# Inverses by row tiles, variance in halves, cubes on GpSimd and products of zeros in the attention of a vision transformer block

**Profiler page.** How to read it: one execution, slowest core, us unless ns; L and a number is a source line. 1 busy time by engine, 2 the same in 40 slices (tenths; PEclk the granted TensorE clock), 3 DMA queues, 4 the chain that set the end, 5 groups by cost and what they waited for, 6 DMA issues and landing times.

```text
span 112.9 us, 1907 instructions; the slowest of 8 cores (110.3 to 112.9 us)
## 1 busy us (share of the span) xinstructions
PE 101.8 (90%) x668; PEld 87.2 (77%) x668; DVE 70.6 (62%) x188; ACT 68.1 (60%) x149; POOL 18.1 (16%) x25
## 2 busy tenths in 40 slices
PE   6899999983499999999947999999999999999980
PEld 2367677652368558699936999999999999999970
DVE  0239549983045503341688989999989998944451
ACT  5300168499544115531999988899989889736400
POOL 1200000000920006437397001200000000000000
PEclk9999999999555555899995899999999999999999
DMA  3999999999999810000000000000000000000002
GB/s 83 129 268 265 293 274 288 321 334 339 354 354 348 328 70 6 0 0 0 0 0 0 6 0 0 0 0 6 0 0 3 0 0 0 6 0 3 0 12 98
DMA packets 3937, 11.82 MB, mean 105 GB/s; under 512 B 904, under 2 KB 2136, under 8 KB 3416
## 3 DMA queue, kind: packets, MB, share of 16 engines
q1 hardware_dynamic: 3784, 11.65, 33.5%
q10 hardware_dynamic: 144, 0.05, 0.2%
HBM read 11.39 MB, written 0.31 MB: 104 GB/s over the span
## 4 chain that ended last, share of the span: by engine, by line
PE 80%; ACT 11%; DMA 3%; DVE 2%; issue 2%; ACTq 0%
PE ps L414 24%; PE ps L623 22%; PE ps L441 6%; PE ps L565 3%; PE ps L576 3%; PE ps L549 3%; ACT w_hi L701 3%; DMA xl_raw<-xl 3%; PE ps L475 2%; PE ps L602 2%; PE ps L408 2%; PE ps L462 2%; PE ps L505 2%; PE ps L481 2%; ACT gel L822 2%
## 5 line engine op out<-in xcount | busy, mean ns | idle before, releaser
L822 ACT ACTIVATE gel<-u,b_sb 128x304 f32<-128x304 f32 x32 | 17.5, 547 | 7.6 <-DVE u L1032 7.4
L1032 DVE TENSOR_TENSOR u<-ps,r_bc 128x304 f32<-128x304 f32 x32 | 15.0, 472 | 8.4 <-PE ps L623 4.4
L623 PE MATMUL ps<-x_hi,w_hi 128*128 128x304 f32 x64 | 19.8, 310 | 0.4 <-ACT x_hi L808 0.2
L414 PE MATMUL ps<-g_hi,w_hi 128*128 128x304 f32 x64 | 20.1, 314 | 0.0
L414 PE MATMUL ps<-g_lo,w_hi 128*128 128x304 f32 x64 | 19.6, 306 | 0.0
L414 PE MATMUL ps<-g_hi,w_lo 128*128 128x304 f32 x64 | 19.6, 306 | 0.0
L623 PE MATMUL ps<-x_hi,w_lo 128*128 128x304 f32 x64 | 19.4, 304 | 0.0
L701 ACT ACTIVATE w_hi<-w_raw 128x512 fp32r<-128x512 f32 x32 | 19.4, 615 | 0.0
L623 PE MATMUL ps<-x_lo,w_hi 128*128 128x304 f32 x64 | 19.3, 304 | 0.0
L1113 DVE TENSOR_TENSOR g_lo<-gel,g_hi 128x304 fp32r<-128x304 f32 x32 | 16.3, 509 | 2.6 <-ACT g_hi L826 2.6
L1140 POOL TENSOR_TENSOR w_lo<-w_raw,w_hi 128x512 fp32r<-128x512 f32 x9 | 11.6, 1299 | 37.6 <-ACT w_hi L701 37.5
(11 more groups left out here) (126 smaller groups left out, 126.0 us busy)
## 6 DMA issues: line engine op xcount, KB each, us to landing
w_raw<-w_pieces SPq DMA_DIRECT2D x3, 2048.0 KB, 22.0
w_raw<-w_pieces SPq DMA_DIRECT2D x6, 256.0 KB, 9.1
xl_raw<-xl SPq DMA_DIRECT2D x5, 272.0 KB, 6.7
w_raw<-w_pieces SPq DMA_DIRECT2D x1, 1024.0 KB, 11.0
w_raw<-w_pieces SPq DMA_DIRECT2D x1, 512.0 KB, 8.7
out<-out_sb SPq DMA_DIRECT2D x2, 152.0 KB, 1.8
xl_raw<-xl SPq DMA_DIRECT2D x1, 144.0 KB, 3.3
xl_raw<-xl SPq DMA_DIRECT2D x1, 128.0 KB, 3.0
```

The lines of the kernel that those rows point to most:

```text
L414: mm = pe.matmul(dst, a, b, start=(first and n == 0), stop=(last and n == 2))
L623: mm = pe.matmul(ps[:, HID_BANKS[m % HBUF], 0:TOK], w, x[:, k, :], start=(start and n == parts[0]), stop=(stop and n == parts[-1]))
L822: act.activation(gel[:, m % GBUF, :], u[:, m % UBUF, :], ACT.Gelu, bias=b1_sb[:, m:m + 1]).then_inc(gelu_ok, 1)
L1032: dve.tensor_tensor(u[:, m % UBUF, :], ps[:, HID_BANKS[m % HBUF], 0:TOK], r_bc[:, :], ALU.mult).then_inc(u_ok, 1)
```

**Starting point.**

| what | value |
|---|---|
| time, median of 3 runs | 115.17 us (113.86 to 115.23) |
| the profiled execution | 114.75 us, span 112.9 us on its slowest core |
| spans of the eight cores | 110.3 to 112.9 us |
| mean granted TensorE clock of the cores | 0.909 to 0.939 |
| PE busy | 101.8 us, 90% of the span |
| DVE, ACT, POOL busy | 70.6, 68.1 and 18.1 us |
| chain that ended last | PE 80%, ACT 11%, DMA 3% |
| cubes of the queries on DVE (L987), two of 128x304 | 0.86 us together |
| sum of the same shape on POOL (L1153), two | 1.63 us together |

**Computes.**

```python
h = patches @ W_lin.T + b_lin                      # then class tokens and positions
x = layernorm(h)
q, k, v = split_heads(x @ w_qkv.T)                 # 16 heads of 16
q = norm(norm(relu(q) + EPS) ** 3); k = norm(norm(relu(k) + EPS) ** 3)
kv = einsum('bhnd,bhne->bhde', k, v)
z = 1.0 / (einsum('bhnd,bhd->bhn', q, k.sum(axis=2)) + EPS)
out = einsum('bhnd,bhde,bhn->bhne', q, kv, z)      # linear attention
out = out + depthwise_conv3(out) + b_dwc
h = h + out @ w_proj.T + b_proj
x = layernorm(h)
y = sum over e of gelu(x @ w1[e] + b1[e]) @ w2[e] + b2[e]     # every token, all 8 experts
h = h + y * norm_g                                 # norm_g from the top gate
```

**Modification.**

- The masked copies of the inverses on ScalarE (`own_inverses`) go. TensorE spreads each image's 16 rows from their own row tile, 3, 3 and 2 images for the three tiles, two slices each, into three other PSUM banks; the denominators share one bank.
- Denominators of a tile are made ahead of the next tile's key-value product.
- The cubes of the queries and the normalising of the last tile's keys go from VectorE to GpSimd.
- The variance of the first layernorm is accumulated from the two squared slices, without their sum; keys begin with the first half.
- The token mean, which was collected in parts of the attention and the feed-forward part, is finished right behind the projection (`mean_of_tokens`, three fp32 products of 304 columns); most pixel products of it run ahead of the keys.
- The identity product that put the tokens under the projection goes; VectorE adds them to the result of the projection (`hc2`), ScalarE copies that to `x_hi` and squares it, VectorE takes `x_lo`.
- The load of the Gelu table moves ahead of the squares of the queries, and ScalarE makes 14 `w_hi` pieces (3, 3, 4, 4) ahead of the feed-forward loop instead of 6; GpSimd makes 12 `w_lo` pieces instead of 9.
- Products of zeros (`keep_clock`): eleven of 304 columns are new between the steps of the attention; of those ahead of the patch slices two are left of four, and the four ahead of the keys go.
- Weights and pixels of the patch product load in separate transfers.

The diff, cut to its core:

```diff
@@ -83,19 +83,18 @@
-WARM = {"start": 7, "slices": 4, "tokens": 4}
...
-HI_AFTER = {"values": 3, "outputs": 2, "norm": 1}
-POOL_LO = 9
-POOL_FIRST = 5
+WARM = {"start": 7, "slices": 2}
...
+HI_AFTER = {"values": 3, "middle0": 3, "outputs": 4, "norm": 4}
+POOL_LO = 12
+POOL_FIRST = 8
 LO_LATE = 4
-MEAN_AT = 6
 RESIDUAL_AT = (8, 10)
...
 GATE_AT = MT - 4
+GROUPS = 4
 GATE_STEPS = 14
-GROUPS = 4
...
@@ -214,18 +212,19 @@
         K_BANKS = (4, 5, 6)
-        V_BANKS = (4, 0, 1)
+        V_BANKS = (4, 7, 0)
         ps_q = ps[:, 0:2, 0:TOK]
...
-        DEN_BANKS = (4, 5, 6)
-        O_BANKS = ((2, 7), (4, 5), (2, 7))
-        ps_proj = ps[:, 0:2, 0:TOK]
...
+        DEN_BANK = 1
+        INVERSE_BANK0 = 4
+        O_BANKS = ((2, 7), (0, 6), (2, 7))
+        ps_proj = ps[:, 4:6, 0:TOK]
...
@@ -366,12 +364,24 @@
         def _(sp):
-            for i in range(PKT):
-                if i == 0:
-                    sp.dma_start(xl_raw[:, i, PTOK:], xl[:, i, PTOK:]).then_inc(ld_x[i], 16)
-                    sp.dma_start(xl_raw[:, i, 0:PTOK], xl[:, i, 0:PTOK]).then_inc(ld_pix0, 16)
-                else:
-                    sp.dma_start(xl_raw[:, i, :], xl[:, i, :]).then_inc(ld_x[i], 16)
+            def patch_weights(i):
+                sp.dma_start(xl_raw[:, i, PTOK:], xl[:, i, PTOK:]).then_inc(ld_lin[i], 16)
...
+            def pixels(i):
+                sp.dma_start(xl_raw[:, i, 0:PTOK], xl[:, i, 0:PTOK]).then_inc(ld_pix[i], 16)
...
+            patch_weights(0)
+            pixels(0)
+            patch_weights(1)
+            pixels(1)
+            patch_weights(2)
+            pixels(2)
+            patch_weights(3)
+            patch_weights(4)
+            pixels(3)
+            patch_weights(5)
+            pixels(4)
+            pixels(5)
             keys, values = (w_pieces[:, 0:KT, i * D:i * D + D] for i in range(2))
...
@@ -421,11 +431,22 @@
-            def variance(dst, done):
...
+            def variance(dst, k, first, last):
...
+                if first:
+                    pe.matmul(dst, zeros(TT), zeros(NT), start=True, stop=False, skip_group_check=True)
                 for t in range(NT):
-                    mm = pe.matmul(dst[:, t:t + 1], sq[:, 0, toks[t]], mean_w[:, 0:1], start=True, stop=True)
-                mm.then_inc(done, 1)
+                    mm = pe.matmul(dst[:, t:t + 1], sq[:, k, toks[t]], mean_w[:, 0:1],
+                                   start=False, stop=last, skip_group_check=True)
+                return mm
...
+            def mean_of_pixels(slices):
...
+                for k in slices:
+                    g = 32 * (k % GROUPS)
+                    mm = pe.matmul(by_image(ps_m[g:g + 32, :])[:, :, 2:SEQ], lin_sum[:, k:k + 1].to_broadcast([128, 32]),
+                                   by_image(xl_raw[:, k, 0:PTOK]), start=False, stop=False, skip_group_check=True)
+                return mm
...
@@ -444,36 +464,32 @@
-                    pe.wait_ge(ones_ok, 1)
+                    pe.wait_ge(ones_ok, 2)
                     pe.wait_ge(table_sums, 2 * KT)
...
-            def group_rows(n):
...
-                g = n % GROUPS
-                return ps[32 * g:32 * g + 32, 3, 0:TOK]
...
-            def mean_of_pixels(slices):
...
-                for k in slices:
-                    pe.matmul(by_image(group_rows(k))[:, :, 2:SEQ], lin_share[:, k:k + 1].to_broadcast([128, 32]),
-                              by_image(xl_raw[:, k, 0:PTOK]), start=False, stop=False, skip_group_check=True)
...
-            def mean_of_projection():
...
-                pe.wait_ge(proj_share_ok, 1)
-                for k in range(KT):
-                    mm = pe.matmul(group_rows(PKT + k), proj_share[:, k:k + 1].to_broadcast([128, 32]),
-                                   conv[:, k, :], start=False, stop=True, skip_group_check=True)
-                mm.then_inc(mean_ps, 1)
+                    pe.matmul(ps_m, zeros(128), zeros(TOK), start=True, stop=False, skip_group_check=True)
+                    mean_of_pixels([0])
...
+            def mean_of_tokens():
...
+                pe.wait_ge(mean_ok, 1)
+                pe.matmul(ps_m, group_w[:, :], mean_sb[:, :], start=True, stop=False, skip_group_check=True)
+                for k in range(KT):
+                    mm = pe.matmul(ps_m, proj_sum[:, k:k + 1].to_broadcast([128, 128]), conv[:, k, :],
+                                   start=False, stop=(k == KT - 1), skip_group_check=True)
+                mm.then_inc(m_ps, 1)
...
+            def key_half(t, k):
...
+                return pe.matmul(ps[0:TT, K_BANKS[t], 0:D], hc_flat[:, k, toks[t]], w_raw[:, k, 0:D],
+                                 start=(k == 0), stop=(k == KT - 1))
...
                 for k in range(KT):
-                    mm = pe.matmul(ps[0:TT, K_BANKS[t], 0:D], hc_flat[:, k, toks[t]], w_raw[:, k, 0:D],
-                                   start=(k == 0), stop=(k == KT - 1))
+                    mm = key_half(t, k)
                 mm.then_inc(k_ps, 1)
...
@@ -482,16 +498,18 @@
-            keep_clock(WARM["tokens"], bank=7)
-            pe.matmul(ps_m, zeros(128), zeros(TOK), start=True, stop=False, skip_group_check=True)
+            mean_of_pixels(range(1, 5))
             pe.wait_ge(ld_k, 16)
-            pe.wait_ge(hc_ok, KT)
-            keys(0)
...
+            pe.wait_ge(hc_ok, 1)
+            key_half(0, 0)
+            pe.wait_ge(fixed_mean_ok, 1)
+            pe.wait_ge(sq_ok, 1)
+            variance(ps_var1, 0, True, False)
+            pe.wait_ge(sq_ok, KT)
+            variance(ps_var1, 1, False, True).then_inc(var_ps, 1)
+            key_half(0, 1).then_inc(k_ps, 1)
             pe.wait_ge(sq_sum, 1)
-            pe.wait_ge(fixed_mean_ok, 1)
-            variance(ps_var1, var_ps)
-            pe.matmul(ps_s, mean_w[:, :], sq[:, 0, :], start=True, stop=True).then_inc(s_ps, 1)
+            pe.matmul(ps_s, mean_w[:, :], sq_both[:, :], start=True, stop=True).then_inc(s_ps, 1)
             keys(1)
...
@@ -542,12 +560,13 @@
-                pe.wait_ge(z_ok, t + 1)
+                pe.wait_ge(z_inv_ok, t + 1)
                 pe.wait_ge(ld_rows, ALL_ROWS)
-                _, inverse = denominators(t)
-                for k in range(KT):
-                    mm = pe.matmul(inverse[:, k, :], head_rows[0:DEN_ROWS[t], k * 128:k * 128 + 128],
-                                   z_own[0:DEN_ROWS[t], t, 0:TI - SKIP[t], :], start=True, stop=True)
+                for k in range(KT):
+                    for i in range(TI - SKIP[t]):
+                        part = slice(i * ROW_TILE, i * ROW_TILE + HEADS)
+                        mm = pe.matmul(inverses(t)[:, i, k, :], head_rows[part, k * 128:k * 128 + 128], z_inv[part, t, :],
+                                       start=True, stop=True)
                 mm.then_inc(z_ps, 1)
...
@@ -555,6 +574,8 @@
                     pe.wait_ge(kvp_sb, 2)
+                if t == 1:
+                    pe.wait_ge(kvp_sb, NT)
                 if t == 2:
...
@@ -579,31 +600,33 @@
             kv_product(0)
+            pe.wait_ge(s_ok, 1)
+            values(1)
             pe.wait_ge(q_pos_ok, 1)
-            values(1)
-            pe.wait_ge(q_pos_ok, KT)
             values(2)
+            denominator_products(0)
             kv_product(1)
-            denominator_products(0)
+            spread_inverses(0)
             kv_product(2)
-            spread_inverses(0)
+            keep_clock(4)
             denominator_products(1)
-            pe.wait_ge(lin_share_ok, 1)
-            mean_of_pixels(range(0, GROUPS))
             outputs(0)
+            keep_clock(3)
             spread_inverses(1)
             denominator_products(2)
+            keep_clock(4)
             outputs(1)
-            mean_of_pixels(range(GROUPS, PKT))
             spread_inverses(2)
...
-            pe.wait_ge(v_ok, NT)
+            mean_of_pixels([5]).then_inc(mean_ps, 1)
+            outputs(2)
...
+            pe.wait_ge(proj_c_ok, KT)
             for k in range(KT):
-                pe.matmul(ps_proj[:, k, :], ident, hc_flat[:, k, :], start=True, stop=False, skip_group_check=True)
-            outputs(2)
-            pe.wait_ge(proj_c_ok, KT)
-            projection(0, 1, False)
+                pe.matmul(ps_proj[:, k, :], zeros(128), zeros(TOK), start=True, stop=False, skip_group_check=True)
+            projection(0, 0, False)
+            projection(1, 1, False)
             projection(2, 2, True)
+            mean_of_tokens()
...
@@ -636,35 +659,29 @@
                 hidden_part(0, 0, range(0, 2), start=True)
-                mean_of_projection()
                 pe.wait_ge(x2_lo, 1)
...
                 hidden_part(0, 1, range(0, 2))
-                weights_ready(1)
-                hidden_part(1, 0, range(3), start=True)
                 pe.wait_ge(x2_lo, 2)
                 hidden_part(0, 1, range(2, 3), stop=True).then_inc(hid_ps, 1)
-                hidden_part(1, 1, range(3), stop=True).then_inc(hid_ps, 1)
...
-            weights_ready(2)
```

(150 more changed lines are left out.)

**Predicted.** Where the change acts, TensorE and what it waits for were taken to bound the kernel. The terms 4 + 3 - 1 + 2 + 2.8 gave 10.8, less 1.3 for new waits 9.5: from 115.2 to 105.7 us, range 102.3 to 109.3.

**After the run.** The edit saved 9.9% of the run time.

| | before | after |
|---|---|---|
| median time | 115.08 us (113.86 to 115.23, 4 runs) | 105.0 us (103.09 to 106.97, 4 runs) |
| ratio | 1 | 0.901, 95% interval 0.889 to 0.914 |
| the profiled execution, its span | 114.75 us, 112.9 us | 103.09 us, 101.0 us |
| spans of the eight cores | 110.3 to 112.9 us | 97.8 to 101.0 us |
| mean granted clock of the cores | 0.909 to 0.939 | 0.983 to 1.0 |

The ratio is worth 11.4 us, to about 103.7 us; the median of all four executions lies above that, because the ratio leaves out the two slower ones (106.11 and 106.97 us), in which two and four cores had clocks of 0.967 and lower.

A forecast was written before the change was run, and what follows sets the result against it.

The forecast's parts named there:

- First inverses: Start of the first spread in the attention: without masked copies on ScalarE it moves from 29.8 to near 25.5 us, 4 us.
- TensorE's list and the clock: Attention to projection: removed products about 3 us, additions minus 1 us, full clock 2 us (half of 3 to 4).
- the zeros and the lost wait: From 32 us to the projection: if these hold full clock, 3 to 4 us come off; half of it taken.
- The token mean behind the projection: Three products behind the projection: 2 to 4 us at either clock, from 1.38 us of one at half speed.
- all additions: Zeros 1.5 to 3 us, mean products 2 to 4, VectorE hop 0.5; mostly in waits, so 1 us in all.
- Head of the loop: Start of the feed-forward loop: the 2.0 us wait for the mean copy and its 1.38 us product go; 2.8 us.
- New waits: No place named: 1.3 us of the 10.8 us sum given to new waits, leaving 9.5 us.
- The other side: Zeros and mean products at half clock, ScalarE splits and slow GpSimd holding up outputs and weights: 117.4 us; slower 0.01.

**Why the prediction was right, and where it missed.**

The forecast was 105.7 us in a range of 102.3 to 109.3. The ratio of 0.901 puts the changed kernel at about 103.7 us, and the median of all its executions is 105.0 us. The time is right, and most terms of the sum. Two terms were mis-sized, the products of the token mean (forecast 2 to 4 us, 1.4 measured) and the new waits (forecast 1.3 us, none measured on core 0). On the clock the prediction named two causes in one breath and left open what each does.

**The main cause.** The largest single part of the 11.4 us is the wait of TensorE ahead of the first spread of inverses, with the clock that was lost to it. With a wait of 3.7 us put back there, and all else kept, the changed kernel stands at 0.973 of the time before instead of 0.901: 8.3 us. Part of these 8.3 us are the eleven products of zeros, which such a wait turns from a gain into a cost. Taken back in the other order, the changed kernel stands at 0.918 without its zeros, and at 0.954 with the wait put back as well. In microseconds: the zeros 1.9 (not clear of noise in the time of the slowest core), the wait 4.2, and 5.3 for all that was still changed in that last kernel. Moving the product of the token mean one piece later in the kernel before brought 2.8 us by itself. If it is worth as much in the changed kernel, some 2.5 us remain (the identity product of 2.32 us among them); they weren't taken apart.

**First inverses, forecast 4 us.** The step: the inverse was there at 26.2 us while its spread waited up to 29.8 us behind three weight splits and masked copies on ScalarE; without the copies it starts near 25.5 us. Measured, the median of the cores went from 29.6 to 25.6 us. Right, and mainly for the reason given: 3.0 of the 4.0 us are the shorter stretch from the inverse to its spread (3.96 to 0.93 us), and 1.0 is the inverse itself, which comes sooner. Removing only half of the wait, by making the masks ahead of the splits in the kernel before, brought the spread 1.7 us forward and gave 1.5 us.

**TensorE's list and the clock, forecast 4 us net (3 for removed products, 2 for the clock, 1 lost to additions).** Measured 4.5 us between the first spread and the loop. The size was right, at the median core. The prediction let "the zeros and the lost wait" hold the clock, took half of the price for it, and didn't say whether one of the two would do. The runs show that both are needed. Without the zeros and without the wait the clock fell to half between 29 and 32 us on all eight cores, and the loop started 2.2 us later. With the zeros and the wait it fell too, and then the zeros, at half clock on the path, made the kernel 2.2 us slower than without them. Only with the zeros and no wait did it stay at 1.0, on six cores of eight in the profiled execution and nearly on a seventh (0.995); core 2 lost it and was the slowest. The zeros alone, in the kernel before, won it back on six cores of eight and changed the time by nothing clear (115.64 beside 115.02 us).

The Trainium skill, "TensorE: Matmul & The Clock Gate", section "HAM oscillation — how this bites in real kernels", describes a kernel in which TensorE's waits for data put the clock back to half each time, so that every stretch of work starts slow. The trace agrees for the wait: behind idle stretches of 3.0 to 3.7 us the granted clock fell to 0.50 in each kernel that had one. But here it fell without such a wait as well: in the changed kernel without zeros it fell on a core on which PE was busy for 3.75 of the 4 us from 26 to 30 us, and was 0.50 in the next 4 us.

**The token mean behind the projection, forecast 2 to 4 us for its three products.** This step failed in its size. At full clock the three products take from 35.96 to 37.32 us on core 0, 1.4 us, and the new hop through VectorE and ScalarE, done with its first `x_hi` at 36.74 us, runs in the same time. Before, 0.3 us lay between the projection and the loop. The net price is thus some 1 us, which is what the sum had for all additions.

**Head of the loop, forecast 2.8 us.** The step: a wait of 2.0 us for the mean copy and its product of 1.38 us go. The loop became 3.3 us shorter on core 0 (64.5 to 61.2 us) and 4.8 us on the slowest core (66.0 to 61.2 us), whose clock fell to half behind the wait; that it would be more there was forecast too. Moving the product past the wait in the kernel before gave 1.6 us on core 0 and 2.8 us in the time. The rest of the 3.3 us are mostly products: the mean of the projection (0.64 us on the slowest core's chain) and that of the tokens, which now stand ahead of the loop.

**New waits, forecast 1.3 us.** This term failed. No wait for ScalarE's splits or for the slow cubes on GpSimd shows on core 0, where PE is busy throughout from 26 to 38 us. On core 2, the slowest, PE idled for 1.18 us within the attention; the profile shows nothing that released it, and its cause stays open. These 1.3 us, with the 0.5 each by which the attention and the loop gained more than forecast, are 2.3 us: the marks of the cores add up to 11.8 us where 9.5 were forecast. The ratio gives 11.4.

**The other side.** A time of 117.4 us was to come of zeros and mean products at half clock and of held-up outputs. The first half of that exists: with the wait put back, zeros included, the clock was at half on all cores and the changed kernel took 112.8 us. It needed a wait that the change had removed.

**What to carry to other kernels.**

Before sizing a filler of zeros, look for the long wait ahead of it. In this kernel the same eleven products brought the feed-forward loop 2.2 us forward on the median core with no wait before them (1.9 us in the time, not clear of noise), and cost 2.2 us behind a wait of 3.7 us. A copy or mask that stands in one engine's list behind unrelated work costs that work's time, and the row of the waiting engine names it only by the last instruction; the longest entry just ahead in the releaser's list is what to look for. Judge such a change on all cores: where the slowest sets the time, a clock won back on six of eight can bring nothing, as it did with the zeros alone in the kernel before (115.64 beside 115.02 us).

**What the runs showed of the hardware.**

- The granted clock fell to half, from 2.4 to 1.2 GHz, with PE at work: in the changed kernel without zeros PE (core 4) was busy 3.29 of 4 us from 26 to 30 us, and had a mean clock of 0.54 in the next 4 us; on core 1 it was busy 3.75 of 4 us, and the clock was 0.50 in the next 4. With the eleven products of zeros among the same work both cores kept 1.00.
- It doesn't come back at once with work. In the kernel before it stayed at 0.50 through the attention (core 0: from 34 to 42 us), with PE busy nearly all of the time, and rose in the stretch of the projection.
- The same wait has different outcomes. The wait of 2.0 us for the token mean in the kernel before left the clock at 1.00 on six cores; on cores 5 and 6 it fell to 0.50, and their loop took 1.4 us longer.
- Cores that run the same program differ: with the zeros alone in the kernel before, the mean clocks ran from 0.907 to 0.984 in one execution, and spans from 106.2 to 113.0 us. In the changed kernel core 2, which sat idle for 1.18 us at 30.2 us where core 0 did not, fell to 0.68 from 32 to 36 us, and is the slowest. Why the zeros win the clock back on six cores of the kernel before and on none of the changed kernel with the wait wasn't settled.
